# mLSTM stage of a vision tower: input channels laid out for packed row groups, peaks spread by ScalarE, side work and thresholds placed elsewhere in the loop

### What is the reference?

```
xm, z = x @ W_up                       # 192 -> 2 x 288
xs = silu(causal_conv4(xm))            # 4 taps inside each image
q, k, v = xs @ Wq, xs @ Wk, xm @ Wv
ig, fg = [q, k, v] @ Wi + bi, [q, k, v] @ Wf + bf
log_D[s,t] = cumsum(log_sigmoid(fg))[s] - cumsum(...)[t] + ig[t]   (t <= s)
m = max_t log_D;  D = exp(log_D - m);  C = (q k^T / sqrt(36)) * D
h = (C / (max(|sum_t C|, exp(-m)) + eps)) v
h = layernorm over the 36 channels of a head, * norm_w
out = x + ((h + skip * xs) * silu(z)) @ W_down
```

### What does the change do?

Channels lie in blocks of 128 partitions. The inputs are taken as channels 0 to 127 and 64 to 191 (overlapping), so a sum over 192 is one matmul with 128 rows and one with 64, and the 64-row ones of two outputs stand in turn in the upper and lower half of the array. The inner 288 channels are 128, 128 and a last block in which the 32 that remain stand four times over, so that two outputs of `queries` or `keys` can take their last 32 rows from two different groups of rows. `values` is computed straight from the inputs, with W_up and Wv multiplied in the prologue (`wuv`). The gates' biases are added by VectorE. `spread_peaks` and the product with skip go to ScalarE; `right` is written whole, as one activation for each of its four blocks. `thresholds` stands before `up`, and in place of one wait for all of `raised` each matmul of `scores` waits for the copy that frees its own bank. On VectorE the work for later stages stands between `add` and `conv`, and `settle` is cut in two parts for two of its groups of tiles. The core of the diff:

```diff
-                    pool.tensor_tensor(scale[:, p % 2], sz[:], nw[:].unsqueeze(2).broadcast_to([CH, MC, C]), ALU.mult)
-                    F.then(pool.tensor_scalar(shift[:, p % 2], xs[:], skip[:, 0:1], None, ALU.mult))
+                    pool.tensor_tensor(scale[:, p % 2], sz[:], nw[:].unsqueeze(2).broadcast_to([128, MC, C]), ALU.mult)
+                    pool.wait_ge(c_sk, p + 1)
                     pool.tensor_tensor(shift[:, p % 2], shift[:, p % 2], sz[:], ALU.mult).then_inc(g_y, 1)
 
-                def spread_peaks(p):
-
-                    pool.wait_ge(g_y, p + 1)
-                    pool.wait_ge(g_m, 2 * p + 2)
-                    for a in range(2):
-                        r = slice(64 * a, 64 * a + NH)
-                        ins = pool.tensor_tensor(right[r], gm[r, :].rearrange("p (u n) -> p u n", u=G).unsqueeze(2).broadcast_to([NH, G, 4, T]),
-                                                 pick[r].unsqueeze(1).broadcast_to([NH, G, 4, T]), ALU.mult)
-                    ins.then_inc(g_r, 1)
...
+                    def out(m):
+                        b, half = ((0, 0), (0, 1), (1, 0), (2, 0), (4, 0), (4, 1))[m]
+                        return bank(b)[:, half * C:half * C + C]
+
                     for m in range(2 * MC):
                         if p and m == 4:
                             pe.wait_ge(c_q, 2 * p - 1)
                             pe.wait_ge(g_i, p)
-                        o = m % 2 * C
-                        for k in range(2):
-                            ins = pe.matmul(bank((0, 1, 4)[m // 2])[0:CH, o:o + C], wup[:, k, m * CH:(m + 1) * CH], hT[0:CH, p % 2, k, :],
-                                            start=(k == 0), stop=(k == 1))
-                        if m % 2:
-                            ins.then_inc(p_up, 1)
+                        side = m in (2, 4, 5)
+                        pe.matmul(out(m), wup[:, side, m * 128:(m + 1) * 128], hT[:, p % 2, side, :],
+                                  start=m not in (1, 5), stop=False, skip_group_check=True)
+                    for pair_of in ((0, 2), (1, 4), (3, 5)):
+                        for side, m in enumerate(pair_of):
+                            r = slice(64 - 64 * side, 128 - 64 * side)
+                            ins = pe.matmul(out(m), wup[r, 1 - side, m * 128:(m + 1) * 128], hT[r, p % 2, 1 - side, :],
+                                            start=False, stop=True, skip_group_check=True)
+                            if m in (1, 2, 5):
+                                ins.then_inc(p_up, 1)
...
-                        for k in range(MC):
-                            ins = pe.matmul(bank(u)[0:T, 0:INNER], xm[:, k, cols(u)], wv[:, k, :], start=(k == 0), stop=(k == MC - 1))
+                        pe.matmul(bank(u)[0:T, 0:INNER], hT[:, p % 2, u, cols(u)], wuv[:, u, :], start=True, stop=False)
+                    for u in range(G):
+                        r = slice(64 - 64 * u, 128 - 64 * u)
+                        ins = pe.matmul(bank(u)[0:T, 0:INNER], hT[r, p % 2, 1 - u, cols(u)], wuv[r, 1 - u, :], start=False, stop=True)
                     ins.then_inc(p_v, 1)
...
-                        o = m % 2 * C
-                        for k in range(MC):
+                        for k in range(2):
                             pe.wait_ge(c_xs, MC * p + k + 1)
-                            ins = pe.matmul(bank(b0 + m // 2)[:, o:o + C], w[:, k, m * 128:(m + 1) * 128], xs[:, k, :],
-                                            start=(k == 0), stop=(k == MC - 1 and not (gate and m == 0)))
+                            pe.matmul(out(m), w[:, k, m * 128:(m + 1) * 128], xs[:, k, :], start=(m % 2 == 0 and k == 0), stop=False,
+                                      skip_group_check=True)
                         if gate and m == 0:
-                            for k in range(2):
-                                n = CH + k
-                                ins = pe.matmul(bank(b0)[:, 0:C], wgx[0:n, k, :], hT[0:n, p % 2, k, :], start=False, stop=(k == 1))
+                            pe.matmul(out(0), wgx[:, 0, :], hT[:, p % 2, 0, :], start=False, stop=False, skip_group_check=True)
+                            pe.matmul(out(0), wgx[64:128, 1, :], hT[64:128, p % 2, 1, :], start=False, stop=False, skip_group_check=True)
+                    pe.wait_ge(c_xs, MC * (p + 1))
+                    for m in (0, 2, 1, 3):
+                        r = slice(32 * (m // 2), 32 * (m // 2) + 32)
+                        ins = pe.matmul(out(m), w[r, 2, m * 128:(m + 1) * 128], xs[r, 2, :], start=False, stop=True, skip_group_check=True)
...
-                        pe.wait_ge(c_xm, 2 * p + 4)
-                        pe.wait_ge(c_z, 2 * p + 4)
                     if p:
                         pe.wait_ge(c_add, p)
                     if p == 4:
                         pe.wait_ge(bits.scaled, 1)
                     for u in range(G):
                         for a in range(2):
+                            if p + 1 < NP:
+                                pe.wait_ge(*((c_xm, 2 * p + 3 + a) if u == 0 else (c_z, 2 * p + 4)))
                             r = slice(64 * a, 64 * a + 64)
                             pe.matmul(bank(4 * u + a)[0:T, 0:4 * T], left[r, cols(u)], right[r, u].rearrange("p j n -> p (j n)"),
                                       start=True, stop=True).then_inc(p_d, 1)
+                        if u == 0 and p + 1 < NP:
+                            pe.wait_ge(c_z, 2 * p + 3)
...
-                            ins = pe.matmul(bank(5)[0:T, u * D:u * D + D], y[:, k, cols(u)], wd[:, k, :], start=(k == 0), stop=(k == MC - 1))
+                            r = slice(96 if k == MC - 1 else 0, 128)
+                            ins = pe.matmul(bank(5)[0:T, u * D:u * D + D], y[r, k, cols(u)], wd[r, k, :], start=(k == 0), stop=(k == MC - 1))
...
+                for c in range(2):
+                    for m in range(MC):
+                        ins = pe.matmul(bank(6 + c)[:, 0:INNER], wupT[:, m, 64 * c:64 * c + 128], wv[:, m, :], start=(m == 0), stop=(m == MC - 1),
+                                        skip_group_check=True)
+                ins.then_inc(p_wuv, 1)
+                pe.wait_ge(s_wuv, 1)
                 values(0)
...
                     output(p)
-                    if p + 2 < NP:
-                        up(p + 2)
                     if p == 3:
                         pe.wait_ge(c_k, 2 * p + 4)
                         bits.totals(pe)
                     if more:
                         thresholds(p + 1)
+                    if p + 2 < NP:
+                        up(p + 2)
...
-                    act.wait_ge(p_up, 3 * p + 1)
+                    act.wait_ge(p_up, 3 * p + 2)
                     act.copy(xm[:, 0:2], pair(0, 2)).then_inc(c_xm, 1)
-                    act.wait_ge(p_up, 3 * p + 2)
-                    act.copy(xm[:, 2], bank(1)[0:CH, 0:C]).then_inc(c_xm, 1)
-                    act.copy(zr[:, 0], bank(1)[0:CH, C:2 * C]).then_inc(c_z, 1)
+                    act.copy(xm[:, 2], bank(1)[:, 0:C]).then_inc(c_xm, 1)
                     act.wait_ge(p_up, 3 * p + 3)
+                    act.copy(zr[:, 0], bank(2)[:, 0:C]).then_inc(c_z, 1)
                     act.copy(zr[:, 1:3], pair(4, 2)).then_inc(c_z, 1)
...
+                    act.activation(shift[:, p % 2], xs[:], ACT.Copy, scale=skip[:, 0:1]).then_inc(c_sk, 1)
...
+                def spread_peaks(p):
+                    act.wait_ge(g_m, 2 * p + 2)
+                    for j in range(4):
+                        ins = act.activation(right[:, :, j, :], gm[:].rearrange("p (u n) -> p u n", u=G), ACT.Identity, scale=pick[:, j:j + 1])
+                    ins.then_inc(g_r, 1)
...
                         turned(p + 2)
-                        raised(p + 2)
+                    if more:
+                        spread_peaks(p + 1)
+                    if 5 <= p < 8:
+                        bits.scalar(act, p - 5)
                     if more:
                         thresholds(p + 1)
-                    if 5 <= p < 8:
-                        bits.scalar(act, p - 5)
+                    if p + 2 < NP:
+                        raised(p + 2)
...
-                    if p == NP - 1:
-                        settle(1)
+                    if p >= NP - 2:
+                        settle(1, p - NP + 2, 2)
                     add(p)
+                    if p < 4:
+                        bits.step(dve, p)
+                    if p in (4, 8):
+                        rest.gather(dve, (p - 4) // 4)
+                    if p in (6, 7):
+                        settle(0, p - 6, 2)
+                    if 6 <= p < 9:
+                        bits.step(dve, p - 2)
                     if p + 2 < NP:
                         conv(p + 2)
-                    if p < 4:
-                        bits.step(dve, p)
-                    if 6 <= p < 9:
-                        bits.step(dve, p - 2)
-                    if p in (4, 8):
```

(57 more changed lines are left out.)

116 lines of the change are left out of this document (60 added, 56 removed).

### What does the profiler show before the change?

The page is one execution under the profiler, slowest core; times in us unless marked ns, Lnnn a source line. Parts: engine busy times, 40 slices in busy tenths (PEclk is TensorE's granted clock), DMA queues, the critical chain, the costliest instruction groups (busy, mean ns, idle before and its releaser), DMA issues. The chain is left out here.

```text
span 2555.8 us, 46822 instructions
## 1 busy us (share of the span) xinstructions
PE 2157.6 (84%) x17545; PEld 1896.9 (74%) x17545; DVE 1480.3 (58%) x3843; ACT 871.0 (34%) x1874; POOL 902.0 (35%) x834
## 2 busy tenths in 40 slices
PE   7999995589789956996899979998999996663598
PEld 7888884477668756995677768887999996552488
DVE  1676776656667764533999863333444336777434
ACT  0333436633244413333456521111111113676111
POOL 0233234700021063555656530330233331472446
PEclk9999996789989957997999989998999998655599
DMA  8900000090000054551000005012666652000353
GB/s 249 215 1 1 1 1 20 3 228 2 1 2 2 2 182 141 188 177 61 11 11 11 1 22 198 27 38 102 222 214 217 213 179 63 1 1 1 120 170 124
DMA packets 117733, 218.79 MB, mean 86 GB/s; under 512 B 14028, under 2 KB 89752, under 8 KB 110724
## 3 DMA queue, kind: packets, MB, share of 16 engines
q1 hardware_dynamic: 106596, 195.13, 24.8%
q0 software_dynamic: 10912, 20.67, 2.5%
HBM read 164.63 MB, written 51.11 MB: 84 GB/s over the span
## 5 line engine op out<-in xcount | busy, mean ns | idle before, releaser
L2616 POOL COPY bl_swiglu_w<-ahead_w2swiglu_w 128x1152 f32 x51 | 58.2, 1144 | 272.3 <-PE psum L2676 213.4
L2718 ACT ACTIVATE bl_swiglu_sg<-psum 128x384 f32<-128x384 f32 x102 | 50.1, 491 | 303.2 <-PE psum L2665 303.2
L2654 PE MATMUL psum<-bl_swiglu_xt,bl_swiglu_w 128*128 128x128 f32 x1224 | 147.4, 278 | 2.2 <-DVE bl_swiglu_hid L2771 1.6
L2654 PEld LDWEIGHTS psum<-bl_swiglu_xt,bl_swiglu_w 128*128 128x128 f32 x1224 | 145.6, 195 | 2.8 <-issue 2.8
L2745 DVE COPY bl_swiglu_xt<-psum 128x256 f32<-128x256 f32 x51 | 21.7, 425 | 198.0 <-PE psum L2635 198.0
L2132 POOL DMA_INDIRECT rows_in<-tower_h,tower_spots x66 | 65.2, 987 | 173.4 <-DVE tower_spots L3069 140.1
L2730 ACT ACTIVATE bl_gelu_hid<-psum,bl_gelu_w 128x128 f32<-128x128 f32 x258 | 71.3, 377 | 110.9 <-POOL bl_gelu_w L2616 108.2
L2676 PE MATMUL psum<-bl_swiglu_w,bl_swiglu_hid 128*128 128x192 f32 x612 | 107.9, 326 | 0.0
L2676 PEld LDWEIGHTS psum<-bl_swiglu_w,bl_swiglu_hid 128*128 128x128 f32 x612 | 98.3, 190 | 0.1
L2931 PE MATMUL psum<-tower_xT,shared_w 128*128 128x256 f32 x432 | 96.4, 379 | 0.6 <-ACT tower_xT L2995 0.6
L3001 ACT ACTIVATE shared_sg<-psum 128x512 f32<-128x512 f32 x54 | 32.2, 597 | 187.8 <-PE psum L2938 187.8
(11 more groups left out here) (682 smaller groups left out, 6053.3 us busy)
## 6 DMA issues: line engine op xcount, KB each, us to landing
bl_swiglu_w<-in_swiglu_w SPq DMA_DIRECT2D x51, 1152.0 KB, 5.1
bl_gelu_w<-in_gelu_w SPq DMA_DIRECT2D x43, 576.0 KB, 4.2
bl_relu_w<-in_relu_w SPq DMA_DIRECT2D x25, 576.0 KB, 4.3
rows_in<-tower_zeros SPq DMA_DIRECT2D x1, 14065.0 KB, 60.9
rows_in<-tower_zeros SPq DMA_DIRECT2D x1, 13968.0 KB, 59.4
ahead_w2swiglu_w<-in_swiglu_w SPq DMA_DIRECT2D x1, 9216.0 KB
tok_x<-in_x SPq DMA_DIRECT2D x11, 648.0 KB, 12.4
ahead_w2gelu_w<-in_gelu_w SPq DMA_DIRECT2D x1, 5400.0 KB
```

The costliest lines, as they stand in the source:

```text
L2616: pool.tensor_copy(w2[:, n % DEEP], w2all[:, e, :].rearrange("p e n -> p (e n)")).then_inc(s_w2, 1)
L2654: pe.matmul(up_tile(n, j, i, side), w[:, o:o + 128], xt[:, n % 2, side, :], start=(i == 0), stop=False, skip_group_check=True)
L2718: act.activation(sg[:, j], bank_pair(n, j)[:, 0, 0:3 * BLOCK].rearrange("p (i n) -> p i n", i=3), ACT.Silu).then_inc(s_silu, 1)
```

### What were the times without the change?

| | |
|---|---|
| median of 3 runs | 2559.42 us (2558.42 to 2560.35) |
| profiled execution, its own time | 2557.59 us |
| its span | 2555.8 us, mean granted TensorE clock 0.89 |
| TensorE busy | 2157.6 us (84%) |
| VectorE, ScalarE, GpSimd busy | 1480.3 (58%), 871.0 (34%), 902.0 (35%) |
| the mLSTM stage | from 60 to 405 us of the span |

### What was expected?

TensorE plus two short stretches of the other engines' chain bound the kernel. Groups fall from 28.3 to 26.2 us; in all 19.1 less than 2557.59 gives 2538.5, plus 1.8 for the median: forecast 2540, range 2527 to 2552.

### Did it help?

The edit saved 0.56% of the run time.

| | before | changed |
|---|---|---|
| median of 12 runs each, taken together | 2561.19 us (2552.00 to 2570.08) | 2545.82 us (2535.94 to 2557.50) |
| profiled execution, its own time | 2557.59 | 2551.11 |
| its span | 2555.8 | 2549.3 |

The ratio is 0.9944, 95% interval 0.9927 to 0.9960. The forecast was 2540 with 2527 to 2552. A second set of 12 runs of the same kernel gave 2550.70, ratio 0.9968 (0.9955 to 0.9980). The profiled execution is one of the longest of its own twelve, so its span is only 6.5 us shorter while the medians are 15 apart. Both the small gain and the scatter go with one thing that the profile of the changed kernel shows.

What follows compares the result with a forecast made beforehand.

Steps and rivals of the forecast that it cites:

- S(0): Start of the first outer product of group 0: forecast 97.6, 1.6 us later than before.
- The clock: Rival, chance 0.17: lighter TensorE work and a new wait before attend bring 1.2 GHz stretches, six or seven more at 1.3; 2548.
- `up` to S: From the start of `up` to the first outer product: 3.9 us instead of 5.5, 1.6 less a group.
- Attend behind VectorE: Attend's first input comes from VectorE's second weighing at S+5.7, where attend began at S+6.1: 0.4 less a group.
- The stall of the normalisation: VectorE's chain to `hn`: about 0.7 of the 1.3 us stall from GpSimd stays, 0.6 less a group.
- Keys: Key matmuls with the last block packed: 4.0 us against 4.4, 0.4 less a group.
- Peaks on ScalarE: Four activations replace two long GpSimd operations: 1.0 to 2.1 us, hidden under the output and `up`, gaining nothing.
- Output: Last block has 32 rows, unpacked: two round trips into another row size, 0.75 us more; thresholds after it 0.15 more.
- Prologue: Work before the first outer product: new weight-product records, a wait for their copy and later gates make S(0) 1.6 us later.
- Halves do not run together: Rival, chance 0.06: packed half-matmuls kept apart by outputs, waits or 32-row weights; 29.3 us a group, about 2568.
- no change: Rival, chance 0.04: weighing behind the convolution comes another 2 us late in every group; 2558 to 2562.
- theory B: Follow-up theory, no chance given: the new loop's waits, 0.33 ahead of outer products and 0.41 ahead of attend, cause long 1.2 GHz running.

Runs made afterwards that it cites:

- e3: Changed kernel plus eight repeated packed 64-row matmuls ahead of values, so attend no longer waits; 2539.88 us, ratio 0.9921 against the kernel before.
- e5: Changed kernel, but the first outer product waits for all copies of up's outputs instead of single banks; 2542.96 us, ratio 0.9928 against the kernel before.
- e1: Changed kernel with the 64-row matmuls of values made whole, 128 rows with zero weights in the extra ones; 2534.20 us, ratio 0.9906 against the kernel before.
- e2: Changed kernel plus four repeated whole matmul records ahead of values, so attend no longer waits; 2540.36 us, ratio 0.9927 against the kernel before.
- e4: Changed kernel with values, the output's last block and the gates' second part as whole 128-row matmuls with zeros; 2525.89 us, ratio 0.9868 against the kernel before.
- e11: Changed kernel with only the output's last block made whole, 128 rows; 2546.85 us, ratio 0.9963 against the kernel before.
- e9: Kernel with values, output and gates whole, plus 648 KB of unread loads ahead of the stage, the size of the dropped tables; 2525.35 us.
- e0: The changed kernel run again without any edit; 2550.70 us, ratio 0.9968 against the kernel before.
- e7: Kernel with values, output and gates whole, plus repeated whole matmuls of values covering the wait before attend; 2525.64 us, ratio 0.9878 against the kernel before.
- e10: Kernel with values, output and gates whole, and the last block of queries and keys whole too; 2528.91 us, ratio 0.9891 against the kernel before.
- e6: Kernel before with only its order changed: thresholds ahead of up, outer products waiting for single banks, no packing; 2552.60 us, ratio 0.9980.

### Why the prediction came out as it did

The time fell into the range, 6 us above the forecast, but by the wrong sum: stretches at the lower clock that cost far more, against an earlier start and a shorter group. That they nearly cancel is luck; the second set, 2550.70, is close to the range's upper end. Forecast and profile, from S(0) to the end (97.3 is the forecast's 97.6 less the 0.3 for the loads):

| step | forecast | measured |
|---|---|---|
| S(0) | 97.3 | 93.85 |
| clean group, nine times | 26.2 | 25.65 |
| surplus of the fourth group | 0.8 | 0.95 |
| half-speed stretches in them | 5.0 | 27.9 |
| S(9) to S(10) | 23.6 | 23.08 |
| behind S(10) | +0.6 | -0.9 |

-3.45 - 5.0 + 0.15 + 22.9 - 0.5 - 1.5 is +12.6, and the profiled execution came 12.6 above the 2538.5 of the sum. From there to the forecast 1.8 were added, as the old kernel's three runs had it; the changed kernel's median lies 5.3 below its profiled execution, which hides part of the miss.

- **The clock, the step that failed.** The forecast took "5.0 for as many half-speed stretches", of 1.0 to 1.3 us each. There are seven in the profile, at 3.1 us (6.8 long) or 4.7 (10.2 long). The rival was in the list with 0.17 and 2548, and the two sets of runs, 2545.82 and 2550.70, are nearest to it. It foresaw a stretch in nearly every group (seven of nine have one) but had its price at a third: it took 1.3 for each, the price of the old loop's 3.4 us ones, where 3.1 and 4.7 are measured. Of its two reasons one failed, since TensorE is busy for 24.8 of 25.65 and not for some 22 of 26.2; the other, the new wait before attend, is borne out as far as e3 and e5 go. Without that wait (e1, e2, e3, e5) the stretches are at most 6.8 us and their cost 7 to 13; with whole gates and output on top (e4) they are 3.4.
- **`up` to S**: forecast 3.9, measured 119.52 - 115.44 = 4.08, waiting 0.33 for the copy of `xm`, as said. It is TensorE's next limit.
- **Attend behind VectorE**: forecast S+5.7, measured S+5.60 behind the second weighing (L856); values end sooner. Right.
- **The stall of the normalisation**: forecast 0.7 left of 1.3, measured 0.59 for an operation (L864) that took 0.17 before, 0.4 left, and again its end (103.49) is the end of GpSimd's product (103.47). `hn` is there at S+13.93, not S+14.3.
- **Keys** 3.97 (4.0), **queries** under the chain to `hn`: right. **Peaks on ScalarE** 1.57 in all, between the bounds of 1.0 and 2.1, and hidden: right.
- **Output**: with the thresholds 2.66 instead of 2.85. e11 gives the round trips 0.35, where 0.75 was put down: the price from the earlier trace rows holds where both changes are paid in sight, twice two of them here cost less than half.
- **Prologue**: from the stage's start to S(0) 38.70 us, before 35.85: 2.85 more, where 1.6 was forecast. That the start itself comes 5 us sooner was not; the forecast priced the loads by net bytes (0.3), and by e9 the dropped tables alone may be worth 0.7 to 2.7.
- **Halves do not run together** and **no change** did not come: packed `up` and keys take their forecast time.

**What stays open.** The runs side by side; wait and stretch are of the nine groups from S(0) to S(9) of one profile, the clock is the mean of all runs of a kernel over the whole program:

| kernel | wait ahead of attend, a group | longest stretch | granted clock |
|---|---|---|---|
| before | 0.18 in one group, else none | 3.4 | 0.888 |
| changed, e0, e11 | 0.40 | 10.2 | 0.883, 0.882, 0.881 |
| e1 | 0.10 | 6.8 | 0.890 |
| e2, e3, e5 | none | 6.8 | 0.889, 0.887, 0.887 |
| e4, e7, e10 | 0.10, none, 0.10 | 3.4 | 0.890 each |
| e6 | 1.35 in one group, else none | 10.2 in that group, else up to 6.8 | 0.888 |

Stretches of 10.2 us stand only in kernels, and in e6 only in the group, with a wait of 0.40 or more right ahead of attend. Filling it with packed matmuls (e3), with whole ones (e1, e2), or shifting it elsewhere without added work (e5) all brought them down; that is theory B, for this wait and not for the one ahead of the outer products. The Trainium skill (TensorE: Matmul & The Clock Gate, "A second HAM failure mode: psum-queue depth-cycling") puts such a back and forth of the clock down to short idle times between groups of matmuls; for this wait the traces agree, but with the longer one of e5 (1.34) they do not. The step from 6.8 to 3.4 us is not the wait's: e1 and e4 both have 0.10. It came with whole gates and output together, and the output's alone do not give it while the wait stands (e11). Whether the gates alone would was not tried, nor the wait's removal with nothing else moved, so why a stretch starts, and why some groups escape, is not shown. Nor have the other 2 to 4 us of the earlier start a cause that was tried.

### What carries over to other kernels?

Packing half-filled matmuls shortens the clean period by what the rows say, but only where TensorE's time is on the path; where it only makes TensorE wait for another engine, it gains nothing in the clean group and here went with a lower clock. There try the rows filled with zeros: with values, gates and output so, the kernel was 20 us faster than the packed form. Cut the windows at the loop's period and read the granted clock of each: one clean group hides that most groups run below full clock. When an edit is meant to move one cause, read the wait of the other again: e1 and e5 moved the wait ahead of attend as well. Compare such kernels by many runs, since two sets of twelve of the same kernel lay 5 us apart.
